# All five groups of a row's counts turned by DMA, none by TensorE, in a four-part graph network

## The diff under test

The buffer in DRAM holds five groups of each block in the order of their columns. Beside the graph attention, every group is turned by DMA and stored. The local attention loads five groups of each block; the turning matmuls, their two PSUM tiles, the copies on ScalarE and the waits between them are gone, and the groups are summed in the order 0 to 4.

```diff
--- before.py
+++ after.py
@@ -88,12 +88,7 @@
         x_dram, x_dram2, x_dram3 = (nc.dram_tensor(f"x_dram{k}", (NP, D), fp32, kind="Internal").ap() for k in range(3))
 
 
-        turned_dram = nc.dram_tensor("turned", (NB, P, (NG - 1) * CHUNK), bf16, kind="Internal").ap()
-
-
-        def group_order(b):
-            own = NG - 1 if b // GB < NG - 1 else 0
-            return [g for g in range(NG) if g != own] + [own]
+        turned_dram = nc.dram_tensor("turned", (NB, P, NG * CHUNK), bf16, kind="Internal").ap()
 
         counts = sb(ctx, "counts", [P, NB, NP], bf16)
         ident = sb(ctx, "ident", [P, P], fp32)
@@ -1558,9 +1553,9 @@
                                                  "z_own", "h", "ones", "no_loops")}
 
             ROWS = ((0, 9), (9, 17), (17, NB))[layer]
-            PIECES = [(b, u, group_order(b)[u]) for b in range(*ROWS) for u in range(NG - 1)]
-
-            LOOPS = [sum(g == b // GB for b, _, g in PIECES[:i]) for i in range(len(PIECES) + 1)]
+            PIECES = [(b, g) for b in range(*ROWS) for g in range(NG)]
+
+            LOOPS = [sum(g == b // GB for b, g in PIECES[:i]) for i in range(len(PIECES) + 1)]
             if general:
                 G = own_shift_sems(tag)
             step = Chain(f"{tag}_dve", nc.vector)
@@ -1583,14 +1578,14 @@
                         load_weights(sp, layer + 1, S["w_in"])
                     if not general:
                         def store(i):
-                            b, u, g = PIECES[i]
+                            b, g = PIECES[i]
                             if g == b // GB:
                                 sp.wait_ge(S["no_loops"], LOOPS[i] + 1)
                             else:
                                 sp.wait_ge(piece_in[i % 2], 16 * (i // 2 + 1))
-                            sp.dma_start(turned_dram[b, :, u * CHUNK:(u + 1) * CHUNK], room[:, i % 2, :]).then_inc(piece_out[i % 2], 16)
-
-                        for i, (b, u, g) in enumerate(PIECES):
+                            sp.dma_start(turned_dram[b, :, g * CHUNK:(g + 1) * CHUNK], room[:, i % 2, :]).then_inc(piece_out[i % 2], 16)
+
+                        for i, (b, g) in enumerate(PIECES):
                             if i >= 2:
                                 sp.wait_ge(piece_out[i % 2], 16 * (i // 2))
                             sp.dma_start(room[:, i % 2, :].rearrange("p (k n) -> p k n", k=GB), counts[:, b, g * CHUNK:(g + 1) * CHUNK], transpose=True).then_inc(piece_in[i % 2], 16)
@@ -1934,7 +1929,6 @@
         def local_layer(hN, source, target):
 
             WD = D + 1
-            BY_DMA = NG - 1
             with ExitStack() as s:
                 slot = sb(s, "v_slot", [P, 2, NB, P], bf16)
                 space = sb(s, "v_parts", [P, (3 * NB * WD + 1) // 2], fp32)
@@ -1949,13 +1943,12 @@
                 al, A, total, nmean, square_sum, rstd = (small[:, t * NB:(t + 1) * NB] for t in range(6))
                 rng = small[:, 6 * NB:6 * NB + 8]
                 neg = A
-                pT = [pb(s, f"v_pT{t}", [P, 1024]) for t in range(2)]
                 pC = pb(s, "v_pC", [P, 1024])
                 pO = pb(s, "v_pO", [P, 1024])
-                names = ("w_in", "const", "tanh", "al", "rng_r", "rng_t", "rng_s", "rng_b", "A", "left", "w", "turned", "copied", "used", "read", "done", "again",
+                names = ("w_in", "const", "tanh", "al", "rng_r", "rng_t", "rng_s", "rng_b", "A", "left", "w", "used", "read", "done", "again",
                          "x_new", "x_out", "var", "std", "loops")
                 S = {n: sem(f"v_{n}") for n in names}
-                by_dma = [[sem(f"v_dma{t}_{u}") for u in range(BY_DMA)] for t in range(2)]
+                by_dma = [[sem(f"v_dma{t}_{u}") for u in range(NG)] for t in range(2)]
                 x_in = [sem(f"v_x_in{t}") for t in range(2)]
                 step = Chain("v_dve", nc.vector)
                 group = lambda g: slice(g * GB, (g + 1) * GB)
@@ -1980,7 +1973,7 @@
 
 
                         def load(b):
-                            for u in range(BY_DMA):
+                            for u in range(NG):
                                 if b >= 2:
                                     sp.wait_ge(S["used"], (b - 2) * NG + u + 1)
                                 sp.dma_start(slot[:, b % 2, group(u), :].rearrange("p c n -> p (c n)"), turned_dram[b, :, u * CHUNK:(u + 1) * CHUNK]).then_inc(by_dma[b % 2][u], 16)
@@ -2012,13 +2005,6 @@
                             v = hN[:, group(g), :]
                             nc.scalar.activation(v, v, ACT.Tanh).then_inc(S["tanh"], 1)
 
-                        def copy(b):
-                            act.wait_ge(S["turned"], b + 1)
-                            if b >= 2:
-                                act.wait_ge(S["used"], (b - 1) * NG)
-                            nc.scalar.activation(slot[:, b % 2, BY_DMA * GB:NB, :].rearrange("p c n -> p (c n)"), pT[b % 2][:, 0:CHUNK], ACT.Copy).then_inc(S["copied"], 1)
-
-                        copy(0)
                         act.wait_ge(S["A"], 1)
                         nc.scalar.activation(A, al, ACT.Exp).then_inc(S["A"], 1)
                         for pair in PAIRS:
@@ -2036,8 +2022,6 @@
                             nc.scalar.activation(rstd[:, group(g)], square_sum[:, group(g)], ACT.Sqrt).then_inc(S["std"], 1)
 
                         for b in range(NB):
-                            if b + 1 < NB:
-                                copy(b + 1)
                             if b:
                                 tanh(b - 1)
                             if b % GB == 1 and b > GB:
@@ -2123,35 +2107,20 @@
 
                     @block.tensor
                     def _(pe):
-                        def turn(b):
-                            if b >= 2:
-                                pe.wait_ge(S["copied"], b - 1)
-                            for k in range(GB):
-                                c = group_order(b)[BY_DMA] * GB + k
-                                ins = nc.tensor.matmul(pT[b % 2][:, k * P:(k + 1) * P], counts[:, b, c * P:(c + 1) * P], identb[:, :], start=True, stop=True)
-                            ins.then_inc(S["turned"], 1)
-
-                        turn(0)
                         pe.wait_ge(S["const"], 1)
                         logit_range_pe(pe, rng, ones, S, pC)
-                        turn(1)
                         for b in range(NB):
                             if b >= 2:
                                 pe.wait_ge(S["read"], b - 1)
-                            for u, g in enumerate(group_order(b)):
-                                if u < BY_DMA:
-                                    pe.wait_ge(by_dma[b % 2][u], 16 * (b // 2 + 1))
-                                else:
-                                    pe.wait_ge(S["copied"], b + 1)
+                            for g in range(NG):
+                                pe.wait_ge(by_dma[b % 2][g], 16 * (b // 2 + 1))
                                 if b == 0:
                                     pe.wait_ge(S["w"], made[g, 2])
                                 for k in range(GB):
-                                    ins = nc.tensor.matmul(pO[:, b % 2 * 512:b % 2 * 512 + 3 * WD], slot[:, b % 2, u * GB + k, :],
+                                    ins = nc.tensor.matmul(pO[:, b % 2 * 512:b % 2 * 512 + 3 * WD], slot[:, b % 2, g * GB + k, :],
                                                            parts[:, g * GB + k, :, :].rearrange("p t w -> p (t w)"),
-                                                           start=(u == 0 and k == 0), stop=(u == NG - 1 and k == GB - 1), skip_group_check=True)
+                                                           start=(g == 0 and k == 0), stop=(g == NG - 1 and k == GB - 1), skip_group_check=True)
                                 ins.then_inc(S["used"], 1)
-                                if u == 0 and 1 <= b < NB - 1:
-                                    turn(b + 1)
 
         def local_attention(hN):
```

## What the kernel has to compute

```python
def _L1_gnn_ref(x, edge_index, W, a_src, a_dst, b):      # graph attention, 3 layers
    loop = jnp.arange(n)
    src = concatenate([edge_index[0], loop]); dst = concatenate([edge_index[1], loop])
    for l in range(3):
        h = x @ W[l]
        e = leaky_relu((h @ a_src[l])[src] + (h @ a_dst[l])[dst], 0.2)
        alpha = softmax of e over the edges of each dst
        x = relu(segment_sum(alpha[:, None] * h[src], dst) + b[l])
    return x

def _L2_gnn_ref(features, adj_nei, high_atts, diff_atts):  # local attention, adj_nei = (src, dst)
    rows, cols = adj_nei
    x = tanh(features)
    score = x[cols] @ high_atts[0] - 0.5 * (x[cols] @ diff_atts[0])
    att = softmax of score over the edges of each row
    return tanh(segment_sum(x[cols] * att[:, None], rows))

x = x + L0(relu(layernorm(x)), ...)        # edge attention
x = x + L1(relu(layernorm(x)), ...)
x = x + L2(relu(layernorm(x)), ...)
x = x + L3(relu(layernorm(x)), ...)        # sums over neighbours and two products, 3 layers
```

## Where the time went without the edit

| what | us |
|---|---|
| median of three executions | 1719.31 |
| the profiled execution | 1716.98 |
| its span | 1715.2 |
| PE busy (matmuls), over the span | 1498.4 (87%) |
| DVE busy | 1097.9 (64%) |
| ACT busy | 405.5 (24%) |
| POOL busy | 465.9 (27%) |
| store of a turned group, 160.0 KB, issue to landing, median | 2.1 |
| load of a turned group, 160.0 KB, issue to landing, median | 2.4 |
| first and last store of graph layer 1, start | 865.0 and 972.5 |
| last product of graph layer 1, start | 1023.2 |

### Its profile

One profiled execution on the slowest core, in us unless ns is written; L12 is line 12 of the kernel. 1 busy time (PEld: TensorE's weight loads), 2 busy tenths in 40 slices (PEclk: granted clock), 3 DMA queues, 4 the chain that ended last, 5 costly groups with the idle time before them and its releaser, 6 DMA issues. The chain is left out here.

```text
span 1715.2 us, 29743 instructions
## 1 busy us (share of the span) xinstructions
PE 1498.4 (87%) x10533; PEld 1188.6 (69%) x10533; DVE 1097.9 (64%) x2954; ACT 405.5 (24%) x1033; POOL 465.9 (27%) x494
## 2 busy tenths in 40 slices
PE   3699999999999945899989998996199799999997
PEld 2466666666666635799979997996056477777775
DVE  8588988988888865687668766886745631111111
ACT  4144444443434314200020002000423201111000
POOL 5477777777777711000000000000000000000000
PEclk9699999999999965899989998998599899999998
DMA  7644444444444404344044304431266300000100
GB/s 258 162 115 125 125 117 124 121 125 115 118 118 116 108 14 117 87 94 92 10 87 96 68 1 90 94 66 39 64 174 177 101 1 0 0 1 0 46 16 17
DMA packets 185531, 145.91 MB, mean 85 GB/s; under 512 B 85989, under 2 KB 176726, under 8 KB 184998
## 3 DMA queue, kind: packets, MB, share of 16 engines
q1 hardware_dynamic: 171066, 115.84, 25.3%
q0 software_dynamic: 13344, 27.57, 6.8%
q10 hardware_dynamic: 972, 0.62, 0.1%
HBM read 92.35 MB, written 27.84 MB: 70 GB/s over the span
## 5 line engine op out<-in xcount | busy, mean ns | idle before, releaser
L398 POOL DMA_INDIRECT e_q<-q_table,src_i x417 | 420.7, 1009 | 164.2 <-issue 150.4
L1676 DVE SCALAR_TENSOR_TENSOR g_acc<-g_acc,g_al,counts 128x640 f32<-128x640 f32 x375 | 326.4, 887 | 96.5 <-PE g_ps L1748 85.8
L1748 PE MATMUL g_ps<-g_val,g_acc 128*128 128x129 f32 x2500 | 285.9, 277 | 4.0 <-ACT g_val L1626 1.9
L1748 PEld LDWEIGHTS g_ps<-g_val,g_acc 128*128 128x128 f32 x2500 | 284.0, 194 | 4.7 <-ACT g_val L1626 4.3
L2426 PE MATMUL i_pZ<-counts,i_first 128*128 (+1 forms) x1500 | 204.8, 298 | 11.5 <-DVE i_first L2484 11.0
L843 PE MATMUL e_pC<-e_koh,e_loh 128*128 128x448 bf16 x834 | 178.1, 338 | 22.5 <-DVE e_koh L638 19.6
L2426 PEld LDWEIGHTS i_pZ<-counts,i_first 128*128 128x128 bf16 x1500 | 147.5, 98 | 66.7 <-issue 13.2
L638 DVE TENSOR_SCALAR e_koh<-e_iota,e_key 128x800 bf16<-128x800 f16 x417 | 170.2, 435 | 0.2 <-PE e_pC L843 0.2
L661 DVE CUSTOM_DVE_ANT_0 e_z<-e_z,e_a,e_lin 128x128 f32<-128x128 f32 x417 | 125.6, 349 | 68.2 <-ACT e_z L499 68.1
L843 PEld LDWEIGHTS e_pC<-e_koh,e_loh 128*128 128x128 bf16 x834 | 75.9, 99 | 120.7 <-DVE e_koh L638 43.6
L488 ACT ACTIVATE e_found<-e_pC 128x448 bf16<-128x448 f32 (+1 forms) x278 | 124.7, 502 | 101.8 <-PE e_pC L843 101.8
(11 more groups left out here) (335 smaller groups left out, 1495.7 us busy)
## 6 DMA issues: line engine op xcount, KB each, us to landing
e_eT<-in_edge_T SPq DMA_DIRECT2D x139, 192.0 KB
turned<-g_room SPq DMA_DIRECT2D x100, 160.0 KB, 2.1
v_slot<-turned SPq DMA_DIRECT2D x100, 160.0 KB, 2.4
counts<-counts SPq DMA_DIRECT2D x3, 2400.0 KB, 16.0
e_drow<-in_dst_jp SPq DMA_DIRECT2D x139, 48.0 KB
e_q<-q_table,src_i POOLq DMA_INDIRECT x417
e_kwin<-k_table SPq DMA_DIRECT2D x139, 16.1 KB
k_table<-counts SPq DMA_DIRECT2D x5, 322.5 KB, 6.9
```

Source lines behind the costliest of these rows:

```text
L398: nc.gpsimd.indirect_dma_start(out=q_rows[:, g % RING, k, :], out_offset=None, in_=table, in_offset=bass.IndirectOffsetOnAxis(ap=ids[:, g, ...
L1676: nc.vector.scalar_tensor_tensor(ring[:, n % SLOT, :], r[:, c % 2, :], C[:, b:b + 1], counts[:, b, c * CHUNK:(c + 1) * CHUNK], ALU.max, AL ...
L1748: ins = nc.tensor.matmul(pO[c % 2][:, at(k, WD):at(k, WD) + WD], ring[:, n % SLOT, k * P:(k + 1) * P], val[:, b, :], start=(b == 0 and k i ...
```

## Forecast, written ahead of the run

TensorE was taken to set the local attention's pace. From 1719.3 us, 6.9 us for the removed turns came off and 0.5 us for stalls was added: about 1712.9 us, range 1709 to 1717.5.

## On the chip

About level: a run takes 0.31% less time than it did.

The changed kernel takes 1713.0 us (median of nine executions, 1711.65 to 1716.42) against 1719.31 us before (nine executions, 1717.13 to 1720.55): a ratio of 0.9969, 95% interval 0.9959 to 0.9979. The profiled execution took 1711.65 us with a span of 1709.9 us (before 1716.98 and 1715.2).

What follows compares the result with a forecast made beforehand.

Steps and rivals of the forecast that it cites:

- The price of a turn: Local attention, TensorE: 115 turns removed from the path at 54 to 94 ns, taken as 60 ns, saving 6.9 us.
- row of 4.33 us: Local attention, TensorE before the change: 25 summing matmuls of 387 columns and five turns of 128 take 4.33 us.
- A stall of 0.5 us at the start: Local attention loads: a fifth 160 KB piece per row causes at most small stalls, about 0.5 us at the start.
- That VectorE does not take over: Local attention: VectorE's reduction waits 1.04 us a row for TensorE, more than the 0.3 us a row gives up.
- That the loads can go faster than 185 GB/s: Local attention: loads reach about 230 GB/s, share near 0.83; if capped at 185, kernel near 1737 us (slower: chance 0.08).
- That the graph attention layers hide the added turning: Graph layers: nine or eight more turned pieces each stay hidden; layer 0's stores end near 847, last product at 852.2 us.

## Review

### Why the prediction was right

The forecast was 1712.9 us, from 1709 to 1717.5, and 1713.0 us was measured. The main cause is what it named: in the local attention TensorE has work without a gap, and the 115 turning matmuls of blocks 2 to 24 stood in that stream. With the turns alone put back into the changed kernel, unread and unwaited for, it took 1719.62 us, the time of before (ratio 0.9999, 0.9991 to 1.0008); with twice as many it took 1724.68 us. In the local attention the time from the first to the last summing matmul was 119.7 us before, 113.4 after, 119.6 with the turns back and 126.1 with twice the turns.

- **The price of a turn** was set a little too high: 60 ns, between 54 ns (by columns) and 94 ns (busy time over count). The runs give 55 ns. At the full granted clock a row took 4.434 us with five turns, 4.160 us without and 4.713 us with ten (means over 19 rows, from start to start): 54.7 ns each for five, 55.3 for ten. So the turns did not fill gaps between sums. A turn costs its columns (0.427 ns a column), as a sum of 387 columns does at 166.4 ns (0.430). The 22 full rows that lost their turns at this clock make up 6.0 of the stage's 6.2 us. The busy time per turn was misleading upwards because a group of five counts as busy until its last one leaves the pipeline: one such group before the change starts at 1255.49 us and is busy for 0.44 us, but the next sum starts at 1255.77, 0.28 us or five times 56 ns behind it. The forecast's row of 4.33 us was too short, since it divided 20 us by a count that takes in the matmuls in flight at the ends of the window; 4.43 us divided by columns gives 55.0 ns. The Trainium skill (TensorE: Matmul & The Clock Gate, section "Wait — 56ns, not 53.3ns?") puts the distance of matmuls at the full clock at the columns divided by 2.4 GHz plus about 2.5 ns; by that page a turn is an estimated 55.8 ns and a sum 163.8 ns. The trace agrees within about 2%, with 54.7 and 166.4 ns.
- **A stall of 0.5 us at the start** was added for the fifth load. It did not come: TensorE's wait for the loads ahead of block 1 was 1.14 us before and 1.08 us after. This error and the one in the price offset each other: 6.4 us were forecast, and 6.3 us came. That the middle of the forecast came within 0.1 us is luck; that the turns' own time on TensorE is the gain is not.
- **That VectorE does not take over** from TensorE was right, but for its margin one wait alone was looked at. The forecast had VectorE's 1.04 us of waiting a row shrink by 0.3. It grew to 1.37 us (34.2 us over 25 rows) at the reduction of TensorE's sums, because the copies that left ScalarE had stood ahead of the tanh that VectorE waits for, and that wait fell from 22.5 to 8.1 us. With the copies alone put back it rose to 18.4 us again, and the kernel took 1711.92 us, no slower: neither the copies nor this wait was on the path.
- **That the loads can go faster than 185 GB/s** was right. Had that been all they get, the forecast saw a kernel of 1737 us. In full windows from 1280 us on the DMA moved 229 to 232 GB/s, where about 230 was forecast, at a share of 0.77 to 0.79 (0.83 was forecast). A load's median time to land rose from 2.4 to 2.8 us, which the two slots hide. With the added DMA work left out (from block 2 on) the kernel took 1714.14 us, no faster.
- **That the graph attention layers hide the added turning** was right, by less than was said. In the first of them (layer 0) the last store was issued at 849.9 us, where 847 was forecast: 3.5 us for each turned group where 3.46 was taken, and the layer began 0.7 us later. The last product started at 853.5, and the next layer's first DMA was issued at 861.5. With about 2 us for the last store to land, some 9 us are left, so that two more groups would fit into layer 0 and a third would be about its limit (an estimate, not run).

### What to carry to other kernels

Where an engine's stream is full, price what is removed by the distance from start to start in that stream, not by its busy time over its count. A count of instructions in a window comes out too high, since it takes in what is in flight at the window's ends (here 122 listed where 120 start in 20 us). Doubling the removed work in an experiment tells whether the price is real. Work moved to an engine or a queue that has slack costs nothing only if it ends before the stage does, so set the end of the lengthened chain against the stage's own end, layer by layer. Idle time of an engine that follows the bottleneck moves between its waits when other work is taken away, so its size at one wait is no measure of its margin.

### What the runs showed of the hardware

The added turning DMAs did not slow the products on TensorE: with 45 transposes of 160 KB in place of 36 beside it, the first graph layer's 1250 products stretched over 154.1 us, against 153.8. In a full stream at the full granted clock, turns of 128 columns between sums of 387 simply add up: a row of 25 sums took 4.16 us with no turns, 4.43 us with five and 4.71 us with ten. The Trainium skill (VectorE: DVE Perf Modes, section "Rules for kernel authors") says to turn 128 x 128 on TensorE where a destination in PSUM is fine, and by a transposing DMA otherwise. The turned counts here are read from SBUF, so this is its second case, and the measured times agree with it: turning on TensorE was slower by 6.3 us. The reason in this kernel was not the copy out of PSUM, of which no cost showed (1711.92 us with the copies alone put back), but the turns' own time on the engine that sets the stage's pace, while the DMA had room in an earlier stage.
